# An adaptive-norm recurrent block on eight cores: last feed-forward in halves of 128 tokens, numerator formed whole, silu by Exp and Ln, late loads behind x

## The diff under test

The last feed-forward, from the scaled sum RFF to the output, and the second projection of the feed-forward before it (f) are issued in two halves of 128 tokens. The mix of keys in the last feed-forward is folded into two weight matrices, as was done for W_r. The numerator is P + v * XE, scaled once by the sigmoid and the inverse denominator, where before it was v times the sigmoid plus a second term. The decay moves into ZETA, so the Relu and Exp operations of the recurrence need no bias column. The silu of the condition is made by Exp and Ln, and one table load goes. H0 and three of the four mixes TM, TR move from ScalarE to VectorE, and the folding of att_wk moves from ScalarE to GpSimd. The loads of the later modulation columns, mat1 and mat2 wait for x0. The warm-up is five products instead of eight. Below is the core of the diff.

```diff
-GUARD = 43.0
+GUARD = 24.0
...
+        def part(first, second):
+            return lambda b, i: bank[b][(first, second)[i]][:, 0, i * T:(i + 1) * T]
+        f_psum = part("A", "C")
+        x3c, k2_psum, f2_psum = (part("D", "C") for _ in range(3))
+        var4, r2_psum = part("B", "A"), part("B", "A")
...
             sp.dma_start(mat[0][:, :], mats[:, 0:AT[1]]).then_inc(s["mat0"], 16)
+            sp.wait_ge(s["x0"], 16)
+            sp.dma_start(wmod_s[:, 2 * D:], wmod[:, 2 * D:]).then_inc(s["mod_rest"], 16)
             sp.dma_start(mat[1][:, :], mats[:, AT[1]:AT[2]]).then_inc(s["mat1"], 16)
-            sp.dma_start(wmod_s[:, 2 * D:], wmod[:, 2 * D:]).then_inc(s["mod_rest"], 16)
...
-            def x2c_now(b):      # wo_c times VR
-            def x2c_past(b):     # wo_c times RAT
-            def x2_now(b):       # att_wo times VR
-            def x2_past(b):      # att_wo times RAT
+            def x2c_mm(b):
+                pe.wait_ge(d["g"], b + 1)
+                pe.wait_ge(d["wo_c"], 1)
+                mm(x2c(b), wo_c[:, :], G[:, b, :], start=False, stop=True).then_inc(t["x2c"], 1)
+            def x2_mm(b):        # att_wo times G
...
-            def k2(b):
-                pe.wait_ge(d["mk4"], b + 1)
-                mm(k2_psum(b), w("W_k"), MK4[:, b, :], start=True, stop=True).then_inc(t["k2"], 1)
+            def k2(b, i):
+                pe.wait_ge(d["h4"], upto(b, i))
+                pe.wait_ge(g["W_k"], 2)
+                mixed(k2_psum(b, i), "W_k", now_part(H4, b, i), before_part(H4, b, i)).then_inc(t["k2"], 1)
...
-            warm(8, 1, "C")
+            warm(5, 1, "C")
             pe.wait_ge(g["center"], 1)
+            centre1(0), centre1(1), warm(1, 1, "B"), mod_scale(), v1(0), mod_shift(), v1(1), yc(0), mod_shift_centred(), yc(1)
+            warm(2, 1, "A"), v2(0), v2(1), residual_c(0), mod2(), k(0), r(0), k(1), val(0), r(1), den_bonus(0), val(1)
+            den(0), residual_c(1), residual(0), den_bonus(1), x2c_mm(0), den(1), v3(0), x2_mm(0), x2c_mm(1)
+            residual(1), v3(1), x2_mm(1), rf(0), kf(0, 0), kf(0, 1), kf(1, 0), f(0, 0, 0), kf(1, 1), f(0, 0, 1)
+            f(0, 1, 0), f(0, 0, 2), f(0, 1, 1), f(0, 0, 3), rf(1), f(0, 1, 2), f(1, 0, 0), f(0, 1, 3), f(1, 0, 1)
+            centre3(0, 0), f(1, 0, 2), f(1, 1, 0), f(1, 0, 3), v4(0, 0), f(1, 1, 1), centre3(0, 1), f(1, 1, 2)
+            centre3(1, 0), f(1, 1, 3), v4(0, 1), k2(0, 0), v4(1, 0), centre3(1, 1), r2(0, 0), k2(0, 1), v4(1, 1)
+            r2(0, 1), f2(0, 0), r2(1, 0), f2(0, 1), k2(1, 0), r2(1, 1), k2(1, 1), f2(1, 0), f2(1, 1)
...
-                ac(M1[:, b, :], ZETA[:, b, :], ACT.Relu, scale=-1.0, bias=decay[:, :]).then_inc(a["m1"], 1)
+                ac(M1[:, b, :], ZETA[:, b, :], ACT.Relu, scale=-1.0).then_inc(a["m1"], 1)
...
-            def tk4(b):
-                act.wait_ge(d["h4"], b + 1)
-                ac(TK4[:, b, :], before(H4, b), ACT.Copy, scale=unmixed("mu_k")).then_inc(a["tk4"], 1)
...
-            act.preload_act_table_set(ACT_SILU)
-            ac(csilu[:, :], vec[:, COND:], ACT.Silu).then_inc(a["silu"], 1)
             act.preload_act_table_set(ACT_LN_EXP)
+            ce_(), exp_decay(), cl_(), sq1(0), cs_(), sq1(1), ln1(0), rn1(0), ln1(1), rn1(1), sq2(0), sq2(1), ln2(0)
+            rn2(0), ln2(1), rn2(1), rc(0), er(0), m1(0), m2(0), b2(0), xe(0), a2(0), lr(0), m2(1), rs(0), b2(1), rc(1)
...
+            def xv(b):
+                ve.tensor_tensor(XV[:, b, :], value(b), XE[:, b, :], ALU.mult).then_inc(d["xv"], 1)
             def num(b):
-                ve.tensor_tensor(NUM[:, b, :], before(P, b), QV[:, b, :], ALU.subtract).then_inc(d["num"], 1)
+                ve.tensor_tensor(NUM[:, b, :], before(P, b), XV[:, b, :], ALU.add).then_inc(d["num"], 1)
-            def vr(b):
-                ve.tensor_tensor(VR[:, b, :], value(b), RS[:, b, :], ALU.mult).then_inc(d["vr"], 1)
...
+            csilu_(), scale1_column(), decay_row(), xm(0), shift1_column(), xm(1), z(0), shift1_centred_column()
+            h0p(0), z(1), h0(0), h0p(1), centre_wo(), n1(0), h1(0), n1(1), mod2_columns(), h1(1), o(0), zeta(0), mx(0)
+            o(1), zeta(1), bv(0), xv(0), q(0), p(0), mx(1), num(0), bv(1), numr(0), xv(1), g_(0), q(1), p(1), num(1)
+            numr(1), g_(1), h0(1), n3(0), tr(0), tm(0), mr(0), mk(0), x2g(0), n3(1), tm(1), mk(1), ks(0, 0), ks(0, 1)
+            ks(0, 2), x2g(1), mr(1), ks(1, 0), ks(1, 1), rff(0, 0), ks(1, 2), x3(0, 0), rff(0, 1), x3(0, 1), rff(1, 0)
+            x3(1, 0), n4(0, 0), h4(0, 0), rff(1, 1), x3(1, 1), n4(0, 1), h4(0, 1), ks4(0, 0), r2c(0, 0), n4(1, 0)
...
```

More of the change, by code:

```diff
@@ L14 @@
 KT = LIN // D
+PARTS = 2
+T = L // PARTS
 EPS = 1e-5
@@ L52, in build @@
         ident, center, mean_of = sb("ident", D), sb("center", D), sb("mean_of", D)
-        zeros, eps, floor = sb("zeros", L), sb("eps", 1), sb("floor", 1)
-        csilu = sb("csilu", NB)
+        zeros = sb("zeros", L)
+        cc, ce, cl, cs, csilu = (sb(n, NB) for n in ("cc", "ce", "cl", "cs", "csilu"))
         unmix = sb("unmix", len(MIXED))
-        decay, w_row, u_guard = sb("decay", 1), sb("w_row", L), sb("u_guard", 1)
+        decay, w_row, u_gap = sb("decay", 1), sb("w_row", L), sb("u_gap", 1)
         w_now = {w: sb(f"{w}_now", D) for w in MIX_OF}
@@ L75, in build @@
         ZETA, M1, M2, MX, A2, B2, XE, BV = (feat(n) for n in ("ZETA", "M1", "M2", "MX", "A2", "B2", "XE", "BV"))
-        QV, NUM, NUMR, LD, RD, RAT, VR = (feat(n) for n in "QV NUM NUMR LD RD RAT VR".split())
+        XV, NUM, NUMR, LD, RD, G = (feat(n) for n in "XV NUM NUMR LD RD G".split())
         RC, ER, LR, RS = (feat(n) for n in ("RC", "ER", "LR", "RS"))
@@ L88, in half @@
             return lambda b: bank[b][n][:, 0, :]
[L90 to L93, removed]
+        def part(first, second):
+            return lambda b, i: bank[b][(first, second)[i]][:, 0, i * T:(i + 1) * T]
+        xc, recept, x2 = (half("A") for _ in range(3))
+        var1, key, den_psum, var3 = (half("B") for _ in range(4))
+        y, value, rf_psum = (half("C") for _ in range(3))
+        var2, x2c = half("D"), half("D")
+        f_psum = part("A", "C")
+        x3c, k2_psum, f2_psum = (part("D", "C") for _ in range(3))
+        var4, r2_psum = part("B", "A"), part("B", "A")
         def hidden(b, pair):
@@ L125, in before, with part_of, now_part, before_part @@
             return t[:, b, 0:L]
-        s = sems("s", "vec x0 x1 mat0 mat1 mat2 mod_in1 mod_rest store")
[L128 to L134, removed]
+        def part_of(t, b, i):
+            return t[:, b, i * T:(i + 1) * T]
+        def now_part(t, b, i):
+            return t[:, b, 1 + i * T:1 + (i + 1) * T]
+        def before_part(t, b, i):
+            return t[:, b, i * T:(i + 1) * T]
+        def upto(b, i):
+            return b * PARTS + i + 1
+        s = sems("s", "vec x0 x1 mat0 mat1 mat2 mod_in1 mod_rest store")
+        t = sems("t", "mod_scale mod_shift modc later xc v1 y v2 k v r den x2c x2 v3 kf0 kf1 rf f x3c v4 r2 k2 f2")
+        a = sems("a", "ce cl cs decay sq1 ln1 rn1 sq2 ln2 rn2 m2 m1 b2 a2 xe rc er lr rs ld rd sq3 ln3 rn3 tr"
+                      " kr0 kr1 ks3 fc ef lf rf sq4 ln4 rn4 kr4 e2 l2 r2")
+        d = sems("d", "ones pads unmix u_gap w_row gmix cc csilu scale1 shift1 modc xm z h0p h0 n1 h1 gate_parts mod2"
+                      " gates wo_stats wo_mv wo_c o zeta mx bv q p xv num numr g n3 tm tr mk mr x2g"
+                      " ks0 ks1 ks2 rff x3 n4 h4 ks4 r2c t4 x4")
+        g = sems("g", "ident center wk wv wr W_r W_k")
         block = ctx.enter_context(nc.Block())
@@ L157, in warm, with mixed @@
                     mm(bank[b][into][:, 0, 0:D], mean_of[:, :], mean_of[:, :], start=True, stop=True)
-            def mixed(out_t, weight, h, b):
-                mm(out_t, w_now[weight][:, :], now(h, b), start=True, stop=False)
-                return mm(out_t, w_before[weight][:, :], before(h, b), start=False, stop=True)
+            def mixed(out_t, weight, h_now, h_before):
+                mm(out_t, w_now[weight][:, :], h_now, start=True, stop=False)
+                return mm(out_t, w_before[weight][:, :], h_before, start=False, stop=True)
             def centre1(b):
@@ L165, in centre1, with mod_scale, mod_shift, mod_shift_centred @@
                 mm(xc(b), center[:, :], X[:, b, :], start=True, stop=True).then_inc(t["xc"], 1)
-            def mod1():
+            def mod_scale():
                 pe.wait_ge(s["mod_in1"], 16)
[L169 to L176, removed]
+                pe.wait_ge(d["csilu"], 1)
+                mm(mod_first(SCALE1), wmod_s[:, D:2 * D], csilu[:, :], start=True, stop=True).then_inc(t["mod_scale"], 1)
+            def mod_shift():
+                mm(mod_first(SHIFT1), wmod_s[:, 0:D], csilu[:, :], start=True, stop=True).then_inc(t["mod_shift"], 1)
+            def mod_shift_centred():
+                pe.wait_ge(d["shift1"], 1)
+                mm(mod_first(SHIFT1_C), center[:, :], shift1[:, :], start=True, stop=True).then_inc(t["modc"], 1)
```

(133 more changed lines are left out.)

173 lines of the change are left out of this document (69 added, 104 removed).

## The program it belongs to

```python
mod = (silu(c) @ wmod).reshape(16, 6, 1, 128)
sa, ca, ga, sb, cb, gb = (mod[:, n] for n in range(6))
ga, gb = (sign(g) * maximum(abs(g), 0.25) for g in (ga, gb))   # sign(0) = 1
h = layernorm(x) * (1 + ca) + sa
x = x + ga * attn(h)
h = layernorm(x) * (1 + cb) + sb
return x + gb * ffn(h)

def attn(x):                              # shift(h): h of the token before, 0 at first
    h = layernorm(x) * g1 + b1
    k, v, r = (mix(h, shift(h), m) @ W for m, W in ...)        # h*m + shift(h)*(1-m)
    # wkv, token by token, per feature; w = -exp(time_decay), u = time_first
    #   no  = max(o, u + k);  A = exp(o - no);  Bc = exp(u + k - no)
    #   out = (A*p + Bc*v) / (A*q + Bc)
    #   no2 = max(o + w, k);  A2 = exp(o + w - no2);  B2 = exp(k - no2)
    #   p, q, o = A2*p + B2*v, A2*q + B2, no2
    x = x + (sigmoid(r) * wkv(k, v)) @ wo
    h = layernorm(x) * g2 + b2
    kf = relu(mix(h, shift(h), mk) @ wk)**2                    # 512 wide
    return x + sigmoid(mix(h, shift(h), mr) @ wr) * (kf @ wv)

def ffn(x):
    k = relu(mix(x, shift(x), mu_k) @ W_k.T)**2                # 128 wide
    return sigmoid(mix(x, shift(x), mu_r) @ W_r.T) * (k @ W_v.T)
```

## Baseline

| | |
|---|---|
| time, median of 3 | 49.44 us (49.39 to 49.61) |
| profiled execution | 49.52 us, span 47.7 us on its slowest core |
| TensorE products | 40.2 us busy, 84% of the span, 172 instructions |
| weight loads | 31.0 us, 65% |
| VectorE | 30.6 us, 64%, 96 instructions |
| ScalarE | 34.2 us, 72%, 82 instructions |
| chain that ended last | TensorE 47%, ScalarE 30%, VectorE 14%, issue 4% |
| granted TensorE clock | 0.986 to 1.000 on the eight cores |

### Its profile

One profiled execution on the slowest core, in us unless ns is written; L12 is line 12 of the kernel. 1 busy time (PEld: TensorE's weight loads), 2 busy tenths in 40 slices (PEclk: granted clock), 3 DMA queues, 4 the chain that ended last, 5 costly groups with the idle time before them and its releaser, 6 DMA issues.

```text
span 47.7 us, 625 instructions; the slowest of 8 cores (46.4 to 47.7 us)
## 1 busy us (share of the span) xinstructions
PE 40.2 (84%) x172; PEld 31.0 (65%) x172; DVE 30.6 (64%) x96; ACT 34.2 (72%) x82; POOL 3.6 (8%) x13
## 2 busy tenths in 40 slices
PE   1999999999999999999996999999986597782300
PEld 1999798847888868587883885888552282742000
DVE  2133009896999999969987668385607456976520
ACT  0689154999925999999959799999923775998000
POOL 3400000492400000000000000000000000000000
PEclk9999999999999999999999999999999999999999
DMA  0369789720000000000000000000000000000302
GB/s 0 117 169 106 115 194 286 315 111 21 0 0 0 0 7 0 14 0 0 0 0 0 7 0 0 0 0 0 0 0 0 0 0 0 0 0 0 110 6 104
DMA packets 1443, 2.01 MB, mean 42 GB/s; under 512 B 288, under 2 KB 1056, under 8 KB 1440
## 3 DMA queue, kind: packets, MB, share of 16 engines
q1 hardware_dynamic: 1152, 1.84, 14.8%
q10 hardware_dynamic: 288, 0.14, 1.4%
HBM read 1.71 MB, written 0.26 MB: 41 GB/s over the span
## 4 chain that ended last, share of the span: by engine, by line
PE 47%; ACT 30%; DVE 14%; issue 4%; DVEq 0%
PE bank_C L157 8%; PE bank_A L263 6%; ACT LV L297 6%; PE bank_B L188 5%; ACT RN L297 4%; PE bank_D L251 4%; PE bank_B L251 4%; PE bank_A L165 4%; ACT M L297 3%; ACT SQ L297 2%; ACT TK L297 2%; DVE T L645 2%; DVE N L622 2%; PE bank_C L256 2%; DVE H L626 2%
## 5 line engine op out<-in xcount | busy, mean ns | idle before, releaser
L188 PE MATMUL bank_B<-SQ,mean_of 128*128 128x256 f32 x12 | 4.1, 422 | 0.9 <-ACT SQ L297 0.8
L157 PE MATMUL bank_C<-mean_of 128*128 128x128 f32 x16 | 3.8, 431 | 1.1 <-DVE mean_of L652 1.1
L297 ACT ACTIVATE LV<-bank_B,eps 128x256 f32<-128x256 f32 x6 | 2.8, 468 | 2.0 <-PE bank_B L188 1.9
L263 PE MATMUL bank_A<-KS,mat 128*128 128x256 f32 x16 | 4.2, 384 | 0.0
L157 PEld LDWEIGHTS bank_C<-mean_of 128*128 128x128 f32 x16 | 3.5, 330 | 1.1 <-DVE mean_of L652 1.1
L297 ACT ACTIVATE RN<-LV 128x256 f32<-128x256 f32 x8 | 3.3, 416 | 0.3
L263 PEld LDWEIGHTS bank_A<-KS,mat 128*128 128x128 f32 x16 | 3.0, 190 | 0.7 <-issue 0.3
L188 PEld LDWEIGHTS bank_B<-SQ,mean_of 128*128 128x128 f32 x12 | 1.9, 196 | 2.2 <-ACT SQ L297 2.1
L608 DVE TENSOR_TENSOR KS<-KR 128x256 f32<-128x256 f32 x6 | 2.5, 422 | 1.0 <-ACT KR L297 0.8
L430 ACT ACT_TABLE_LOAD x1 | 1.3, 1283 | 1.7 <-PEq L707 1.7
L613 DVE SCALAR_TENSOR_TENSOR RFF<-bank_A,gates,RF 128x256 f32<-128x256 f32 x2 | 1.0, 484 | 2.2 <-PE bank_A L263 2.2
(11 more groups left out here) (153 smaller groups left out, 110.7 us busy)
## 6 DMA issues: line engine op xcount, KB each, us to landing
mat<-mats SPq DMA_DIRECT2D x1, 448.0 KB, 8.5
mat<-mats SPq DMA_DIRECT2D x1, 384.0 KB, 7.7
X<-x SPq DMA_DIRECT2D x2, 128.0 KB, 2.8
wmod_s<-wmod SPq DMA_DIRECT2D x1, 256.0 KB, 7.8
out<-X SPq DMA_DIRECT2D x2, 128.0 KB, 1.7
mat<-mats SPq DMA_DIRECT2D x1, 192.0 KB, 7.2
wmod_s<-wmod ACTq DMA_DIRECT2D x1, 128.0 KB, 3.5
vec<-vecs ACTq DMA_DIRECT2D x1, 7.5 KB, 2.4
```

The lines of the kernel that those rows point to most:

```text
L157: mm(bank[b][into][:, 0, 0:D], mean_of[:, :], mean_of[:, :], start=True, stop=True)
L188: mm(into(b), mean_of[:, :], SQ[n][:, b, :], start=True, stop=True).then_inc(t[count], 1)
L263: ins = mm(f_psum(b), w("ffn_wv", j), KS[:, b, j, :], start=j == 0, stop=j == KT - 1)
L297: return nc.scalar.activation(out_t, source, func, **kw)
```

## Forecast, written ahead of the run

No single engine was taken to bound the kernel, only the chain of waits (TensorE 47%, ScalarE 30%, VectorE 14%). 0.5 + 0.25 + 0.6 + 0.4 - 0.4 + 2.4 = 3.75 us off 49.44 gave 45.7 us, range 44.4 to 47.3.

## Measured

Faster: a run takes 4.1% less time than it did.

The changed kernel takes 47.58 us (median of 5, 47.34 to 48.57) against 49.52 us (median of 5, 49.39 to 49.61): a ratio of 0.9591, 95% interval 0.9557 to 0.9625. That is 1.94 us less, where 3.75 us were forecast. The ratios leave out disturbed runs, those in which one half of the chip was slower than the other or which lay over 1.5% above the fastest of their kernel, and the medians do not.

What follows compares the result with a forecast made beforehand.

Steps and rivals of the forecast that it cites:

- the front: Start of the kernel: five warm-up products instead of eight gain 0.5 us, with x, landing near 3.9 us, then setting the start.
- H0 moved off the chain: Addition for H0 moved to VectorE: takes a 0.49 us step off the chain, of which about 0.25 us is left.
- Recurrence: Numerator formed whole: 0.6 us; Relu and Exp without bias column and moved mixes: 0.4 us, which VectorE takes back.
- Projection in halves: Second projection: weight passes of 0.14 us on 128 columns against 0.22 on 256, costing TensorE about 1.1 us more.
- Last part: From RFF of batch 0 to the last sum, 11.9 us: folded mix and overlapping halves leave a gain of some 2.4 us.
- VectorE operations on half the tokens: Operations on 128 columns estimated at 0.29 us each; 32 half operations at 0.25 us would fill 8 us.
- The rival named: TensorE and VectorE saturated: short passes and added operations hold back the first half, kernel ends at 49.8 us; slower 0.04.

## Afterwards

### Why the prediction missed: the shorter warm-up was counted as a gain and was a loss

**The outcome.** The forecast was 45.7 us, range 44.4 to 47.3, faster with a chance of 0.93. Measured were 47.58 us, against 49.52 before. Faster was right; the gain of 1.94 us was half of the 3.75 us forecast, and the time lies above the range.

**The step that failed is the front.** The forecast let the warm-up shrink from eight products to five as a gain of 0.5 us, with x as the next limit, and added 0.25 us for H0 moved off the chain. It took the length of the later products as given. The front is told here by the start of the second scan O (the running maximum of batch 1): on the slowest core it came 0.94 us later instead of 0.75 us earlier. The main cause of the missing gain is that with five warm-up products TensorE stays at the lower of its two levels (1.2 GHz) longer on one or more of the eight cores. In the profiled execution one core, core 5, had a product over 256 columns take 1.20 us instead of 0.68 us until past 9 us, and started the second O at 16.68 us where the others had it at 14.44 to 15.37 us. So 1.31 us of the 1.69 us missed in the front are this one core's. The number that shows the cause in isolation: the kernel before, with only its warm-up cut from eight products to five, went from 49.46 to 51.03 us, and even its two fastest executions took 50.33 and 50.45 us; in the profiled one four cores had the second O at 16.1 to 16.6 us, the other four at 14.4 to 14.8 us, and everything behind that mark took the same time as ever. The changed kernel was executed nine times in all; eight times its longest core took 45.2 us or more, and the one time that it did not (44.6 us) the kernel ran in 46.43 us.

The Trainium skill, "TensorE: Matmul & The Clock Gate", section "Part 1: The HAM clock gate", says that the lower level is the default and that activity releases it, at a moment that shifts from run to run because the monitor runs free of the kernel's start. The traces agree in kind: in one execution the same product was still at 1.20 us at 7.95 us on one core and at 0.68 us from 5.81 us on another.

**Nor was there 0.5 us to win on the good cores.** The warm-up took 2.50 us instead of 3.78, and the centring began at 3.35 to 4.07 us instead of 4.41 to 4.63. But on the seven cores where it ran without a wait it took 1.9 to 2.4 us, where the earliest core of before took 1.03, and no core began its first variance product before 5.77 us, against 5.64 before. The earliest core had the second O at 14.36 us before the change and at 14.44 us after it. The loads are a second limit that the forecast did not look for. On two cores of the changed kernel VectorE stood 0.95 and 1.15 us for mat1, which waits for x, and they had the second O at 15.16 and 15.37 us. In the kernel before with five products the earliest core waited for the later modulation columns until 10.18 us and began its first key product at 11.28 us, against 11.26 us with eight.

**Undoing the short warm-up did not give all of it back.** With eight products in the changed kernel no core was late (second O at 15.56 us at the latest), yet the time was 47.17 us. The front then gains only 0.18 us on the slowest core against before, and on six cores the last stretches lost up to 0.9 us where the granted clock was near 0.8. The fall was in all three profiles of variants of the changed kernel made on the chip of this run, and in neither of the two made on another chip. With eight products and the late loads also issued early, the kernel took 46.60 us on that other chip, where the unaltered changed kernel took 47.25 us. The second O started no earlier (15.68 us at the latest), so how much of the difference from 47.17 us is the loads, the clock or the chip stays open.

**Recurrence: right in kind, and probably under-sized.** Forming the numerator whole and shedding bias columns was put at 0.6 us net; from the second O to the last scaling the changed kernel needs 7.30 us instead of 8.29, so 0.99 us. Two products per batch (of two passes each) and one VectorE operation per batch are gone, and the Relu operations of the recurrence took 0.40 us instead of 0.49. The two sums do not cover quite the same work: the products of batch 1 and the mixes moved to VectorE fall into the next stretch. The parts were not run one by one. The Trainium skill, "ScalarE: Activation LUTs", section "What ACT_TABLE_LOAD costs", gives about 93 ns for each pointer operand of an activation. The trace agrees (492 to 494 ns for the Relu operations with a bias column, 400 without).

**Projection in halves: the forecast cost did not come.** A weight pass over 128 columns was put at 0.14 us, from six warm-up passes that showed 0.83 us together, and the projection in halves was to cost TensorE 1.1 us (its own figures, 32 passes at 0.14 against 16 at 0.22, give 1.0). In the changed kernel such a pass takes 0.11 us (0.22 us for two on the chain), so 32 of them cost 3.5 us, what 16 passes at 0.215 us cost before. The stretch from the last scaling to the last RFF (the last scaled sum ahead of the last feed-forward) grew by 0.16 us only, net of what the saved products of batch 1 gave back. The 0.83 us contained the filling and draining of the pipe once: four such passes show 0.61 us in the timeline and 0.44 us in the chain of waits.

**Last part: right in size, in part by luck.** The forecast was 2.4 us for the folded mix and the overlap on three engines, the projection's extra cost included. From the last RFF to the end the changed kernel needs 7.26 us instead of 9.62, and with the 0.16 us ahead of it the gain is 2.2 us. As the cost of 1.1 us hardly came, overlap and fold by this account brought about 1 us less than the forecast counted on, and the two errors offset each other. VectorE operations on half the tokens took 0.28 to 0.35 us where 0.29 was estimated; the forecast then counted its 32 of them at 0.25. With whole operations and eight warm-up products the kernel took 50.46 us against 47.17 in halves, so the folded mix alone does not carry the gain. Where the granted clock stayed at 1.00, whole operations needed 22.26 us from the last scaling to the end, halves 19.39 and the kernel before 21.59. So 0.7 us of the difference is a loss against whole operations in their old order, made with calls ordered for halves; that order was not run by itself.

**Summed on the slowest core:** +0.94 - 0.99 + 0.16 - 2.36 = -2.25 us to the last sum, against -1.94 us in the medians of the time. All but the front comes to -3.19 us, against -3.0 us forecast, so the miss is the front's.

**The rival named** was that TensorE and VectorE saturate and the kernel ends at 49.8 us. It did not happen: TensorE was busy 88% of the span and VectorE 72%, and the way from the last scaling to the last sum still shrank from 21.59 to 19.39 us.

### What to carry to other kernels

Warm-up work on TensorE is more than a delay before the first real product. Ask at which level every core will be for the dense work that follows, and look at all cores, as the time is that of the slowest. A start made earlier is worth nothing where the same work then runs at the lower level or a load is not there yet: look at both before cutting a warm-up. Cutting the last chain of short steps into halves paid 2.2 us here, where three engines take turns; the order of the calls was written for it, and whole operations in that order were slower than in their old one.

### What the runs showed of the hardware that was not expected

- In one execution of the changed kernel, one core reached short passes by 5.8 us and another not before 9 us, with the same program. In one of the kernel before with five warm-up products, an idle of 0.53 us before x went with an early rise on one core, and no idle with a late one on another. What decides between them was not found.
- The granted clock does not show this. It reads 1.00 on both cores while the same product takes 1.20 us on one and 0.68 us on the other, and neither does the mean of a core tell them apart: core 5 of the changed kernel has 0.988 and core 7 has 0.984 with a span 1.3 us shorter.
- In the changed kernel with eight products the granted clock fell to 0.84, then 0.81, from 32 to 40 us on core 7, likewise on core 6 of the same die (0.85, then 0.81), and to 0.81 to 0.83 from 32 to 36 us on the four cores of the other die; cores 4 and 5 kept 1.00. The Trainium skill, "TensorE: Matmul & The Clock Gate", section "Part 1: The HAM clock gate", tells of a peak-current limit of 13/16 for a whole die under dense products. The 0.81 agrees with it, but here two cores of one die kept 1.00 while the other two had fallen, so the whole die did not go together.
- The last store can set the span: on core 4 of the changed kernel with eight products the last sum ended at 42.27 us and the span was 45.3 us, while core 7 ended at 43.06 us with a span of 45.2 us.
